# Delta stage with its scan in 32x32 tiles and its loads at the scan's end; experts' products with tokens on rows, weighted on VectorE

**Profile.** One profiled execution on the slowest core, in us unless ns is written; L12 is line 12 of the kernel. 1 busy time (PEld: TensorE's weight loads), 2 busy tenths in 40 slices (PEclk: granted clock), 3 DMA queues, 4 the chain that ended last, 5 costly groups with the idle time before them and its releaser, 6 DMA issues.

```text
span 861.6 us, 10609 instructions; the slowest of 8 cores (855.6 to 861.6 us)
## 1 busy us (share of the span) xinstructions
PE 755.9 (88%) x4155; PEld 388.2 (45%) x4171; DVE 432.6 (50%) x857; ACT 329.9 (38%) x500; POOL 103.1 (12%) x127
## 2 busy tenths in 40 slices
PE   6568978999888899889997979998999887789998
PEld 2446443444343466434443335653444345533443
DVE  2682343788254376359852635535333358534332
ACT  3556230455531345334663116434022355341121
POOL 2157530100000200010000001002000322100000
PEclk9585696999979799999998989989999989799999
DMA  3007900000000000000000020000000000000000
GB/s 67 2 3 216 305 8 1 0 1 1 1 0 1 0 1 2 1 1 1 1 1 0 1 97 1 2 1 0 0 1 0 1 0 2 1 1 0 0 1 13
DMA packets 10070, 15.81 MB, mean 18 GB/s; under 512 B 3970, under 2 KB 6788, under 8 KB 9508
## 3 DMA queue, kind: packets, MB, share of 16 engines
q1 hardware_dynamic: 10020, 15.13, 6.0%
HBM read 14.86 MB, written 0.26 MB: 18 GB/s over the span
## 4 chain that ended last, share of the span: by engine, by line
PE 70%; DVE 15%; issue 6%; ACT 6%; POOL 1%; POOLq 0%; DMA 0%; ACTq 0%; DVEq 0%; SPq 0%; PEldq 0%
PE banks L660 65%; DVE work L1623 5%; ACT L2083 2%; ACT work L2083 2%; ACT delta L2083 1%; PE banks L695 1%; PE banks L804 1%; POOL kept L2486 1%; DVE hT L1501 1%; ACT sq L2083 1%; PE banks L764 1%; PE banks L810 1%; PE banks L680 0%; POOLq L622 0%; DMA ident<-in_ident 0%
## 5 line engine op out<-in xcount | busy, mean ns | idle before, releaser
L2083 ACT ACTIVATE work<-banks 128x512 f32<-128x512 f32 (+8 forms) x261 | 172.8, 681 | 278.9 <-PE banks L660 272.0
L660 PE MATMUL banks<-work,weights 128*128 128x512 f32 (+1 forms) x432 | 211.3, 617 | 7.5 <-DVE work L1833 2.3
L660 PEld LDWEIGHTS banks<-work,weights 128*128 128x128 f32 (+1 forms) x432 | 81.0, 197 | 105.4 <-issue 88.4
L1623 DVE TENSOR_REDUCE work<-banks 128x1 f32<-128x512 f32 (+3 forms) x192 | 113.2, 620 | 28.6 <-PE banks L660 27.4
L660 PE MATMUL banks<-km,qs 128*128 128x512 f32 (+5 forms) x224 | 94.3, 447 | 7.9 <-DVE work L1623 2.7
L1891 DVE TENSOR_TENSOR work<-work,banks 128x512 f32<-128x512 f32 x64 | 44.0, 688 | 100.5 <-ACT work L2083 76.9
L660 PE MATMUL banks<-hT,weights 128*128 128x512 f32 x156 | 79.3, 616 | 3.4 <-ACT work L2083 2.4
L660 PE MATMUL banks<-delta 32*32 32x32 f32 (+7 forms) x1072 | 56.1, 272 | 21.0 <-ACT delta L2083 8.7
L660 PE MATMUL banks<-qa,km 128*128 128x512 f32 (+5 forms) x256 | 71.1, 370 | 0.6 <-DVE qa L1709 0.2
L660 PE MATMUL banks<-zeros_b 128*128 128x512 bf16 (+2 forms) x257 | 65.8, 343 | 1.5 <-issue 0.9
L660 PEld LDWEIGHTS banks<-km,qs 128*128 128x128 f32 x224 | 41.3, 189 | 52.0 <-DVE work L1623 34.7
(11 more groups left out here) (278 smaller groups left out, 785.2 us busy)
## 6 DMA issues: line engine op xcount, KB each, us to landing
weights<-in_mo_gate SPq DMA_DIRECT2D x1, 2048.0 KB
weights<-in_mo_up SPq DMA_DIRECT2D x1, 2048.0 KB
weights<-in_mo_down SPq DMA_DIRECT2D x1, 2048.0 KB, 7.9
weights<-in_ff_w SPq DMA_DIRECT2D x1, 1024.0 KB
delta<-in_band_qk SPq DMA_DIRECT2D x1, 320.0 KB
delta<-in_band_kq SPq DMA_DIRECT2D x1, 320.0 KB
xT<-in_x SPq DMA_DIRECT2D x1, 256.0 KB, 2.8
delta<-in_de_wr_stats SPq DMA_DIRECT2D x1, 256.0 KB, 4.4
```

What stands on the lines that cost most here:

```text
L660: return pe.matmul(o, lhsT, rhs, start=start, stop=stop, skip_group_check=True)
L1623: dve.tensor_reduce(mx[:, g % 2, n:n + 1], s1[:, i % 2, 0:e - a], AX.X, ALU.max)\
L2083: return act.activation(o, i, fn, **k)
```

**Starting point.**

| what | value |
|---|---|
| time, median of 3 | 862.08 us (861.19 to 863.32) |
| profiled execution, its own time | 863.46 us |
| its span, slowest core | 861.6 us (855.6 to 861.6 over the cores) |
| PE busy | 755.9 us (88%) |
| DVE busy | 432.6 us (50%) |
| ACT busy | 329.9 us (38%) |
| POOL busy | 103.1 us (12%) |
| chain that ended last | PE 70%, DVE 15%, issue 6%, ACT 6% |

**Computes.**

```python
# delta stage, per head (4 heads of 32), in chunks of 32 tokens
# q, k normalised, v and k weighted by beta
attn = -tril(k_beta @ k.T, -1); X = inverse of (I - attn)   # per chunk
u, w = X @ v_beta, X @ k_beta
for each chunk i:                                   # the scan
    u_i = u[i] - w[i] @ S
    o[i] = q[i] @ S + tril(q[i] @ k[i].T) @ u_i
    S = S + k[i].T @ u_i
# then two causal filters (3 and 31 taps) over v, and a gated mix of them with o

# end of an ffn stage (route)
shared = swiglu(flat @ W_shared_in) @ W_shared_out
w = top-2 weights of 8 experts                      # [tokens, 8]
h = swiglu(flat @ W1_shared)                        # [tokens, 256]
routed = 0
for e in range(8):
    routed = routed + h @ W2_experts[e] * w[:, e:e + 1]
out = rmsnorm(x + shared + routed, norm2_w)
```

**Patch.** Three things at once. In the delta stage one set of gram products is made instead of two, X comes from the transposed set by a DVE transpose, own scores of all heads share one bank and are made between the levels, and the scan multiplies head by head in 32x32 tiles. The loads wait for the scan's chunk 12, and are in two lots, of which the second is waited for at the first route. In route the experts' products have tokens on rows, four experts to a matmul, and VectorE weighs and adds them, the shared product coming between the second and the third tile's; its sum is turned back by TensorE.

```diff
+STATE, TURN, PAIR, HEADS, OUTPUTS, STATE_TERM, UPDATE = 0, 0, 1, 2, 3, 6, 7
-        AHEAD, BESIDE, BEHIND, STEP_WARM = 4, 1, 5, 256
+        AHEAD, BESIDE, BEHIND = 4, 1, 2
...
 # loads (sync engine); soon: ff_wq, ff_wqs, ff_wc, ff_wk, ff_wks, ff_wv, ff_wo and two biases
-            sp.wait_ge(sig["wu_ready"], 2)
+            sp.wait_ge(sig["u2_ready"], NC - 4)
+            for k in MASKS:
+                load(masks[k], k, loaded_late)
             for k in LATE_CONSTS:
                 load(late[k], k, loaded_late)
-            for k in MASKS:
-                load(masks[k], k, loaded_late)
+            for k in soon:
+                load(w[k], k, loaded_late)
             for k in names:
-                load(w[k], k, loaded_late)
+                if k not in soon:
+                    load(w[k], k, loaded_rest)
 # solve (TensorE)
-                grams(range(HEADS, HEADS + DH), kb_T, k_T)
-                pe.wait_ge(*due("qk_done", 3))
-                grams(TURNED_GRAM, k_T, kb_T)
+                for t in range(NT):
+                    for c in range(CHUNKS):
+                        for n in range(DH):
+                            r, tok = rows_of(n), slice(t * P + c * CHUNK, t * P + (c + 1) * CHUNK)
+                            m = mm(banks[rows_of(c), HEADS + n, t * CHUNK:(t + 1) * CHUNK], k_T[r, tok], kb_T[r, tok])
+                m.then_inc(sig["gram_ready"], 1)
-                pe.wait_ge(*due("xa_ready", 1))
-                pe.wait_ge(*due("gram_done", 2))
-                turn_X()
                 pe.wait_ge(*due("qk_done", 4))
-                for src, bank in ((kb_T, STATE_TERM), (vb_T, UPDATE)):
...
-                own_scores()
+                turn_tokens(kb_T, STATE_TERM)
+                turn_tokens(vb_T, UPDATE)
+                pe.wait_ge(*due("xa_ready", 1))
+                turn_X()
                 for n in range(1, LEVELS + 1):
...
-                    if n > 1:
-                        fill(1, banks[:, STATE_TERM, :])
...
-                    fill(2, banks[:, STATE_TERM, :])
+                    m = own_scores(n - 1)
...
 # the scan (TensorE)
-                        mm(banks[:, STATE_TERM, at:at + DK], spread_w[:, c, :, :].rearrange("p h k -> p (h k)"), states[:, c, :])\
-                            .then_inc(sig["ws_ready"], 1)
-                        stay_warm(banks[:, PAIR, :], STEP_WARM)
+                        for n in range(DH):
+                            r = rows_of(n)
+                            m = mm(banks[r, STATE_TERM, at:at + DK], w_T[r, c * CHUNK:(c + 1) * CHUNK], states[r, c, :])
+                        m.then_inc(sig["ws_ready"], 1)
                         pe.wait_ge(*due("u2_ready", c))
                     if c < NC - 1:
-                        mm(banks[:, TURN, 0:DK], spread_k[:, c, :, :].rearrange("p h k -> p (h k)"), u2[:, c, :], start=(c == 0),
-                           stop=False).then_inc(sig["su_ready"], 1)
+                        for n in range(DH):
+                            r = rows_of(n)
+                            m = mm(banks[r, STATE, 0:DK], keys_turned[r, c, :], u2[r, c, :], start=(c == 0), stop=False)
+                        m.then_inc(sig["su_ready"], 1)
                     if c >= BEHIND:
...
-                    elif 1 <= c < NC - 1:
-                        stay_warm(banks[:, PAIR, :], STEP_WARM)
 # solve (VectorE)
-                dve.tensor_tensor(X, gram, everywhere(below_diagonal), ALU.mult).then_inc(sig["x_step"], 1)
-                dve.tensor_tensor(tiles_X, tiles_X, bc(eye, 1, NC), ALU.add).then_inc(sig["xa_ready"], 1)
+                dve.tensor_tensor(turned, gram_T, everywhere(above_diagonal), ALU.mult).then_inc(sig["x_step"], 1)
+                dve.tensor_tensor(tiles_of(turned), tiles_of(turned), bc(eye, 1, NC), ALU.add).then_inc(sig["x_step"], 1)
+                dve.transpose(X.rearrange("p t h k -> p (t h k)"), turned.rearrange("p t h k -> p (t h k)")).then_inc(sig["xa_ready"], 1)
...
-                for n in range(2):
-                    dve.tensor_copy(f3[r, 2, :], banks[r, HEADS + n, :])
+                dve.tensor_copy(f3[:, 2, :], banks[:, OUTPUTS, :])
 # route (TensorE); the middle products come in the order 2, 3, 0, 1
-                weights_to_rows(cx)
-                for e in range(E_FF):
...
-                    expert_row(six[2 + e % 2], e).then_inc(sig["wbc_ready"], 1)
-                    if e >= 1:
-                        routed(e - 1)
-                routed(E_FF - 1)
+                def experts(t, first):
+                    for x in range(2):
+                        for k in range(2):
+                            c = (k * E_FF + x * E_FF // 2) * P
+                            m = mm(six[first + x], gl[:, 2 + k, t * P:(t + 1) * P], w["ff_w2"][:, c:c + L], start=(k == 0), stop=(k == 1))
+                    m.then_inc(sig["experts_ready"], 1)
...
+                for t in range(NT):
+                    pe.wait_ge(*due("weighed", t + 1))
+                    m = mm(mi[:, t * P:(t + 1) * P], routed[:, t, :], ident[:, :], start=False, stop=(t == NT - 1))
 # route (VectorE)
-                    dve.tensor_tensor(hw[:, e % 2, :, :], gl[:, 2:4, :], bc(six[2 + e % 2], 1, 2), ALU.mult)
+                for t in range(NT):
+                    dve.tensor_tensor(products, banks[:, TILE_BANKS[t]:TILE_BANKS[t] + 2, :].rearrange("p x (e d) -> p (x e) d", d=P),
+                                      bc(g_w[:, t, :], 2, P), ALU.mult)
+                    dve.tensor_reduce(routed[:, t, :], products.rearrange("p e d -> p d e"), AX.X, ALU.add)
...
+                dve.tensor_tensor(xT[:, :], xT[:, :], r2, ALU.add)
 # route (GpSimd)
-                pool.tensor_tensor(xT[:, :], xT[:, :], r2, ALU.add)
```

More of the change, by code:

```diff
@@ L167, in lay_out @@
     a["ff_w1"] = n(s + "W1_shared")
-    a["ff_w2"] = n(s + "W2_experts").reshape(E_FF, 2, P, P).transpose(2, 0, 1, 3).reshape(P, -1)
+    a["ff_w2"] = n(s + "W2_experts").reshape(E_FF, 2, P, P).transpose(2, 1, 0, 3).reshape(P, -1)
     a["ff_gate"] = np.concatenate([n(s + "Wg_gate"), n(s + "We_gate")], 1)
@@ L361, in hybrid_network @@
         turned_X = spread_Y.rearrange("p t c h k -> p (t c h k)")[:, 0:L]
-        spread_w = A.take(NC, DH, CHUNK)
-        spread_k = A.take(NC, DH, DK)
+        w_T = A.take(L)
+        keys_turned = A.take(NC, DK)
         qkv_s = A.take(3, L)
@@ L369, in hybrid_network @@
         rs_x = gram_joins[:, 2:4, :].rearrange("p a (t n) -> p (a t) n", t=NT)
-        below_diagonal, eye, causal_T = (early["tri"][:, CHUNK * n:CHUNK * (n + 1)] for n in range(3))
+        above_diagonal, eye, causal_T = (early["tri"][:, CHUNK * n:CHUNK * (n + 1)] for n in range(3))
         joins = [early["tri"][:, CHUNK * (3 + n):CHUNK * (4 + n)] for n in range(LEVELS)]
@@ L498, in hybrid_network @@
         n_norm, n_solve, n_mix = 16 * 4, 16 * (len(solve_loads) + 1), 16 * len(mix_loads)
-        n_late = 16 * (len(LATE_CONSTS) + len(MASKS) + len(names))
+        soon = [k for k in names if k in ("lo_bqk", "wi_bqk") or k[:4] == "ff_w" and not k[4].isdigit()]
+        n_late, n_rest = 16 * (len(LATE_CONSTS) + len(MASKS) + len(soon)), 16 * (len(names) - len(soon))
         parts = []
@@ L1191, in route, with middle @@
                 m.then_inc(sig["gate_ready"], 1)
-                for u in range(4):
-                    if u == 3:
+                def middle(i):
+                    u = MIDDLE[i]
+                    src = w["ff_in"] if u < 2 else w["ff_w1"]
+                    if i == 3:
                         pe.wait_ge(*due("glu_done", 1))
-                    src = w["ff_in"] if u < 2 else w["ff_w1"]
                     for x in range(2):
                         c = x * HID + (u % 2) * P
-                        m = mm(six[2 * (u % 3) + x], src[:, c:c + P], fl)
+                        m = mm(six[2 * (i % 3) + x], src[:, c:c + P], fl)
@@ L1200, in route @@
                     m.then_inc(sig["mid_ready"], 1)
-                weights_to_rows(cx)
+                def experts(t, first):
[4 more added lines that the diff above has]
+                    m.then_inc(sig["experts_ready"], 1)
+                for i in range(4):
+                    middle(i)
@@ L1202, in route @@
                 pe.wait_ge(*due("glu_done", 2))
+                experts(0, TILE_BANKS[0])
+                pe.wait_ge(*due("glu_done", 3))
+                experts(1, TILE_BANKS[1])
+                pe.wait_ge(*due("glu_done", 4))
                 for k in range(2):
                     mm(mi[:, :], w["ff_out"][:, k * P:(k + 1) * P], gl[:, k, :], start=(k == 0), stop=False)
[L1205 to L1214, removed]
@@ L1223, in route @@
+                m.then_inc(sig["out_ready"], 1)
                 norm_sums(1)
@@ L1290, in solve, with own_scores @@
                 pe.wait_ge(*due("qk_done", 2))
[L1292 to L1303, removed]
+                for t in range(NT):
[4 more added lines that the diff above has]
+                m.then_inc(sig["gram_ready"], 1)
+                def own_scores(t):
```

(84 more changed lines are left out.)

92 lines of the change are left out of this document (40 added, 52 removed).

**Forecast.** It took short matmuls and copies to bound the delta stage, with GpSimd's taps also closing it, and TensorE the route ends. 862.1 - 10 - 8 = 844, plus 1 us for a lower clock: 845 us, range 838 to 854 us.

**Outcome.** Faster: a run takes 1.0% less time than it did.

| | before | after |
|---|---|---|
| time, median of 5 | 862.08 us | 855.24 us (852.42 to 856.04 without the one left out) |
| profiled execution, its own time | 863.46 us | 855.24 us |
| its span, slowest core | 861.6 us | 853.4 us |
| its cores, lowest and median | 855.6 and 856.6 us | 837.0 and 841.9 us |

The ratio is 0.990, with a 95% interval of 0.9869 to 0.9932: faster by 1.0%. A second measurement of the same two kernels gave 852.24 us and a ratio of 0.9835 (0.9782 to 0.9889); the two intervals overlap a little. Executions in which one die of the chip (cores 0 to 3 or 4 to 7) ran over 1% longer than the other at a lower clock are left out of every ratio and range, but not of the medians.

What follows compares the result with a forecast made beforehand.

Steps and rivals of the forecast that it cites:

- 10 us from the delta stage: Delta stage: the gain taken for fewer gram products, a shorter scan and tail; 10 us, not 12, because of GpSimd's taps.
- 8 us from the two routes: Both route parts: 4.1 us less in each, 8 us for both.
- 1 us back for a lower clock: Whole kernel: 1 us added to the forecast time for a lower clock where fillers are gone.
- First level of the delta stage: Before the first level: one gram set, token turns and own scores leave, one DVE transpose comes; about 4 us off.
- The scan: Fifteen delta-stage scan steps: eight small tiles replace full-width weight loads and a filler; 1.45 instead of 1.85 us each, 6 us.
- the filler and the output pieces: Late scan step: 1.59 us of PE, 20 pieces, between two DVE subtractions; a 256-column filler goes.
- GpSimd's additions also close the stage: Delta stage's end: 22 additions of 1.28 us start only 4 to 5 us earlier, so 10 us, not 12.
- Loads 0: Loads moved over the scan's end and mix: small share needed first, the rest has the attention part to land; 0.
- Each route 4.1 us shorter: Each route: eight expert rows go, about 3.8 us; the 21.8 us stretch becomes about 18.3 us, plus a cheaper residual add.
- the residual add: Each route: moves from a 1.35 us step on GpSimd to 0.7 us on DVE.
- The reduction per tile: Route: same size as the 1.22 us product, hidden under the next tile's matmuls except the last, 2.5 us plus turns.

**Why the prediction was right in direction and came out too large.**

The prediction was 845 us, in a range of 838 to 854 us: 10 us from the delta stage, 8 us from the two routes, 1 us back for a lower clock. Measured were 855.24 us against 862.08 us before, a ratio of 0.990: 1.2 us above the range by the median, and 853.5 us if the ratio is applied to the time before. The direction held, the size was about twice the measured one on the slowest core. That 853.5 us still lies in the range is partly luck: the delta stage brought 1 us more than forecast, the two routes 5 to 7 us less, and the slowest core lost some 6 us more against the median core than before, of which the prediction says nothing.

The main cause of the gain is the solve part of the delta stage: in the median core its section fell from 86.0 to 75.0 us, and with the delta stage and the loads changed alone it was 75.2 us and the kernel 1.3% faster (ratio 0.9866, 0.9752 to 0.998). The loads alone change nothing (ratio 1.0001), so it is the delta stage. How its 11 us divide between levels, scan and tail is read from traces; no run changed one of them alone.

Point by point:

- **First level of the delta stage, 4 us forecast.** The first copies behind the first product start at 41.27 us, where they started at 45.79 us: 4.5 us. Right.
- **The scan, 1.45 us a step forecast instead of 1.85 us.** It is 1.28 us, so fifteen steps give 8.5 us and not 6. The clock is at 0.50 before and after; what became shorter is the product that VectorE waits for, 0.33 us for four in 32x32 tiles against 0.64 us for one at full width, twice a step. The prediction also counted the filler and the output pieces as going from between two subtractions. They cost nothing there: VectorE waited 0.73 us for a product before the first outputs, and 0.74 us with them in the queue. The sum did not profit from the larger gain, for the next reason.
- **GpSimd's additions also close the stage; so 10 us and not 12.** Right, and it is the step that a reading of TensorE alone would have missed. The scan's output copy ends at 84.54 us and GpSimd's last addition at 86.82 us, 2.3 us later, and the chain of the changed kernel runs through 14 additions of 1.28 us, one every 1.41 us.
- **1 us back for a lower clock.** The levels lost their fillers: granted clock 0.58 instead of 1.00, and from the copies of the first level to those of the fourth 14.1 us instead of 12.0 us. That is 2.1 us; the term was there and too small. The levels also took in the own scores, so the 2.1 us are clock and own scores together; no run separates them.
- **Loads 0.** With the loads alone moved the ratio was 1.0001 (0.9968 to 1.0035). Right.
- **Each route 4.1 us shorter. This is the step that failed.** In the profiled execution the two routes gave 0.9 us together instead of 8. With the new route part alone, and no 0.81 in it, they gave 3.4 us in the median core: 2.5 and 1.4 us up to the sum where 3.5 us each were forecast, and nothing behind it, where the residual add was to bring 0.65 us each. Three terms were missed, and they do not add up to all of it:
  1. The reduction per tile was taken to cost what the product costs, 1.22 us. It takes 1.89 us, and for the last tile it stands on the chain: 0.7 us a route. A reduction in this kernel that reads 512 elements side by side takes 0.62 us (from PSUM), so an estimate for 1,024 is 1.24 us; this one steps over 512 bytes from element to element. The Trainium skill, page "SBUF — State Buffer", section "Door 1: The DMA port swizzle", says that accesses which leave a 16-byte line at every element pay a penalty. The 1.89 us agree with that, but no run here had the same reduction in contiguous order.
  2. TensorE now waits 2.5 us for VectorE at the end of the products, and the half clock begins earlier: from 1.3 us before to 2.0 us after the sum, where in the kernel before it began 3.1 to 4.7 us after it. So the norm and the next stage's start run at 0.50. The stretch from the sum to the next input grew from 13.8 to 14.1 us and from 13.0 to 13.7 us, though the residual add on VectorE takes 0.69 us instead of a step of 1.35 us on GpSimd. Ten fillers in that wait brought it to 12.5 and 12.3 us: 1.6 and 1.4 us had been given back by the clock. On the slowest core that gain did not show (ratio 0.9836 with fillers, 0.9835 without, each within 0.005 to 0.008).
  3. In the profiled execution the products ran at a granted clock of about 0.81 for 15 us on one die and 4 to 5 us on the other. On core 4 the way from tokens to sum took 33.9 us; in a second profiled execution, with no 0.81, the median core took 30.9 us.
- **Not in the prediction at all: which core is the slowest.** The forecast's 17 us are near the 14.7 us that the median core gained. But the time is that of the slowest core, and that was 11.6 us above the median core, where before it was 5.1 us. Cores 4 to 7 of the profiled execution had the 0.81 in the products alike, and cores 6 and 7 still took 843.4 and 841.4 us. Cores 4 and 5, at 853.4 and 853.0 us, had more half clock later: from 290 us on 73 and 70 us of it, against 56 and 35 us on cores 6 and 7. Why it differs between cores with one program was not found. In a second measurement of the unchanged pair the kernel took 848.0 us whenever no core had a mean clock below 0.90, and 851.7 and 852.8 us when some had. The kernel before shows the same thing on that chip, 861.6 to 864.0 us without such cores and 864.7 to 872.3 us with them. The first measurement had the kernel before at 861 to 864 us in all five, and the changed kernel with a core at 0.891 to 0.895 in each of the four from which the ratio is taken. So the small first ratio may be partly the draw: a second measurement gave 0.9835, with an interval that overlaps the first.

What starts an episode of 0.81 was not found. Early loads do not keep the cores' mean clocks above 0.90 (with early loads and fillers one execution took 845.2 us and two took 854.3 and 854.5 us), late loads do not cause it (with the loads alone moved it was there at 46 us, while DMA was idle and no late load had been issued), and the route's products do not bring it by their shape (the same products ran at 1.00 in five other profiles). The Trainium skill, page "TensorE: Matmul & The Clock Gate", Part 1, states a peak-current limiter that takes a whole die to 13/16 of the clock, 0.8125, once three of its cores run dense matmuls. The value agrees with the 0.81 here, and so does the profiled execution of the changed kernel, where the four cores of a die had it for the same time. Another does not: with the delta stage and the loads changed alone, cores 0 and 1 were at it for 71 us between 20 and 179 us, while cores 2 and 3 of the same die never were.

**What to carry to other kernels.**

Where a faster engine meets a slower helper at the end of a stage, find the helper's last instruction first: it, and not the faster engine, sets what the change is worth. Where work moves from TensorE to VectorE, price the strided reduction from its own access pattern, put the last tile's share on the chain, and look at what TensorE does meanwhile: an idle wait of 2.5 us costs its length and then the half clock behind it. Fillers in the wait got the second part back, 1.5 us a route in the median core, though not visibly in the time of the slowest. On eight cores read the median core beside the slowest, since a change of 15 us a core may show as 7 us or 14 us by how long the slowest core is at a lower granted clock.

**What the runs showed of the hardware.**

- A third granted clock, 0.81, at full TensorE load and at three quarters of it alike (busy 14.00 of 14 us in one stretch, 7.52 of 10 us in another). In four profiled executions of different kernels it held from 20 to about 179 us from the start on two to six of the eight cores, always both of a pair (0 and 1, 2 and 3, 4 and 5, 6 and 7). In that time their clock went to and fro between 0.81 and 0.50 and never stood at 1.00. In a fifth it stood in the two routes alone, on all cores. In none does it appear after 490 us: a stretch of 40 us in the first moe stage with TensorE busy all the time ran at 1.00.
- Products in 32x32 tiles: four of them, for the four heads, took 0.33 us where one full-width product with its 128-column weight load took 0.64 us, both at a granted clock of 0.50. The step of the scan, which has two such products one after the other, fell from 1.85 to 1.28 us.
- Cores with one program differ in how long they are at half clock: 35 to 73 us from 290 us on in one execution, and the two with the most were the slowest by 10 us.
- One fp32 product of 128x512 stands as two records in the trace; sixteen of them make the 32 records of the new route.
